# Time-mix recurrence restructured, values taken from PSUM

## The diff under test

The intermediate tiles of the recurrence are fewer: one difference `dk` between key and decayed running maximum, from which ScalarE makes all three exponentials; keys, values and receptance stay in PSUM, where VectorE and ScalarE read them. VectorE makes the product of decayed weight and value (`evb`) from PSUM. A chunk is alive for five steps. The layer norm's scaling is on ScalarE, the router takes the normed tile before its gain and bias, and the loops are unrolled. The shifted copy of `ei` is stored from the same tile by four DMAs, one for each sequence. The semaphores of the stage are freed behind it.

```diff
@@ -156,12 +160,16 @@
         late = sb("late", [P, LATE])
         r_w = late[:, 0:16].rearrange("p (k e) -> p k e", e=E)
         mu = late[:, 16:22].rearrange("p (i k) -> p i k", k=KD)
-        g1, b1, wd, u_c = (late[:, 22 + 2 * i:24 + 2 * i] for i in range(4))
...
-                            nc.gpsimd.memset(w_pad[:], 0.0)
-                            for j in range(BG):
-                                pool.drain()
-                                nc.gpsimd.affine_select(out=keep[:], in_=keep[:], compare_op=ALU.not_equal, fill=0.0,
-                                                        base=-(j * S + S - 1), pattern=[[0, 1]], channel_multiplier=1)
+                            nc.gpsimd.memset(zero_rows[:], 0.0)
+                            nc.gpsimd.memset(w_tab[:], 0.0)
+                            for k in range(KD):
+                                nc.gpsimd.tensor_scalar(r_wg[:, k], r_w[:, k], g2_c[:, k:k + 1], None, ALU.mult)
                             pool.wait_ge(wneg_done, 1)
+                            nc.gpsimd.memset(e_top[:], E_TOP)
+                            nc.gpsimd.memset(r_low[:], R_LOW)
+                            nc.gpsimd.tensor_tensor(e_room[:], wexp[:], u_c, ALU.subtract)
+                            pool.drain()
+                            nc.gpsimd.tensor_scalar(e_room[:], e_room[:], E_TOP, None, ALU.add)
                             for k in range(KD):
-                                nc.gpsimd.tensor_scalar(w_pad[:, k], w_pad[:, k], wneg[:, k:k + 1], None, ALU.add)
+                                nc.gpsimd.tensor_scalar(w_tab[:, k], w_tab[:, k], wneg[:, k:k + 1], None, ALU.add)
                             pool.drain()
-                            nc.gpsimd.memset(w_pad[:, :, :, 0:1], NEG)
+                            nc.gpsimd.memset(w_tab[:].rearrange("p k (j s) -> p (k j) s", s=S)[:, :, 0:1], NEG)
                         else:
...
+            z_in = yb("z_in", [P, 2, D])
+            xn = yb("xn", [P, 2, KD, BG, SP1])
+            pp, dk, e1b, e2b, e_in, evb, num, den, rw = (yb(n, [P, 2, D]) for n in (
+                "pp", "dk", "e1b", "e2b", "e_in", "evb", "num", "den", "rw"))
...
+            bK, bV0, bV1, bR, bZ, bX, bE, bL = banks
+            bV = (bV0, bV1)
...
+            OUT_PER = 16 * (1 + BG)
...
-
-                    def body(s):
-                        d = s.back(5, G)
-                        if d:
-                            sp.wait_ge(po_ei, d.n + 1)
-                            sp.dma_start(rows_e[bass.ds(d.n * P, P), D:2 * D], ei[:, d.slot]).then_inc(ei_out[d.slot], 16)
-                            sp.wait_ge(ac_sh, d.n + 1)
-                            sp.dma_start(rows_e[bass.ds(d.n * P + 1, P), 0:D], ei_shift[:, d.slot]).then_inc(ei_out[d.slot], 16)
-                    sweep(sp, YSTEPS, YPEEL, NY, body, YTAIL)
+                    for n in range(G):
+                        sp.wait_ge(po_ei, n + 1)
+                        sp.dma_start(rows_e[n * P:(n + 1) * P, D:2 * D], ei[:, n % 2]).then_inc(ei_out[n % 2], 16)
+                        for j in range(BG):
+                            r = n * P + j * S
+                            sp.dma_start(rows_e[r + 1:r + S, 0:D], ei[j * S:j * S + S - 1, n % 2]).then_inc(ei_out[n % 2], 16)
                     sp.wait_ge(zero_out, 16)
-                    for i in range(NY):
-                        sp.wait_ge(ei_out[i], 32 * G // NY)
+                    for i in range(2):
+                        sp.wait_ge(ei_out[i], OUT_PER * G // 2)
+                    nc.gpsimd.memset(xn[:, :, :, :, 0:1], 0.0)
+                    nc.gpsimd.memset(dk[:].rearrange("p r (q s) -> p (r q) s", s=S)[:, :, 0:1], -NEG)
+                    nc.gpsimd.memset(aa[:, :, 0:1], 0.0)
+                    nc.gpsimd.memset(bb[:, :, 0:1], 0.0).then_inc(po_set, 1)
 
...
+                    def rstd3(n):
+                        r = rs3[:, n % 2]
+                        pool.wait_ge(dv_mv, n + 1)
+                        need(pool, ac_z3, n - 1)
+                        nc.gpsimd.tensor_scalar(r[:, 0:1], mv3[:, n % 2, 1:2], EPS, None, ALU.add)
+                        pool.drain()
+                        nc.gpsimd.tensor_tensor(r[:, 1:2], r[:, 0:1], eps_pow[:], ALU.pow)
+                        pool.drain()
+                        nc.gpsimd.tensor_scalar(r[:, 2:3], mv3[:, n % 2, 0:1], -1.0, r[:, 1:2], ALU.mult, ALU.mult).then_inc(po_r3, 1)
+
+                    def numerator(n):
+                        pool.wait_ge(dv_ev, n + 1)
+                        nc.gpsimd.tensor_tensor(num[:, n % 2], num[:, n % 2], aa[:, n % 2, 0:D], ALU.add).then_inc(po_num, 1)
+
+                    def normed(n):
+                        pool.wait_ge(ac_z3, n + 1)
+                        need(pool, ei_out[n % 2], n // 2 * OUT_PER)
+                        nc.gpsimd.tensor_tensor(ei[:, n % 2], z3[:, n % 2], g2, ALU.mult)
+                        pool.drain()
+                        nc.gpsimd.tensor_tensor(ei[:, n % 2], ei[:, n % 2], b2, ALU.add).then_inc(po_ei, 1)
+                    for s in range(G + 5):
+                        w, g = live(s - 2), live(s - 4)
+                        if g is not None:
+                            rstd3(g)
+                        if w is not None:
+                            numerator(w)
+                        if g is not None:
+                            normed(g)
+                        if s == 0:
+                            routing_constants()
 
...
+                    def keys(n):
+                        pe.wait_ge(ac_xn, n + 1)
+                        need(pe, dv_dk, n)
+                        product(n, 0, bK).then_inc(pe_k, 1)
+
+                    def values(n):
+                        need(pe, dv_ev, n - 1)
+                        product(n, 1, bV[n % 2]).then_inc(pe_v, 1)
+
+                    def receptance(n):
+                        need(pe, dv_den2, n)
+                        product(n, 2, bR).then_inc(pe_r, 1)
+
+                    def normed_T(n):
+                        pe.wait_ge(ac_z3, n + 1)
+                        need(pe, ac_zT, n)
+                        for k in range(KD):
+                            last = nc.tensor.transpose(bE[:, k * P:(k + 1) * P], z3[:, n % 2, k * P:(k + 1) * P], ident[:])
+                        last.then_inc(pe_e, 1)
...
+                    for s in range(1, G + 5):
+                        a, b, x, g = live(s), live(s - 1), live(s - 3), live(s - 4)
+                        if b is not None:
+                            keys(b)
+                        if g is not None:
+                            normed_T(g)
+                        if x is not None:
+                            project(x)
+                        if a is not None:
+                            turned(a)
+                        if b is not None:
+                            values(b)
+                            receptance(b)
+                        if g is not None:
+                            router(g)
 
...
+                    def norm_out(n):
+                        act.wait_ge(po_r3, n + 1)
+                        need(act, pe_e, n - 1)
+                        need(act, po_ei, n - 1)
+                        nc.scalar.activation(z3[:, n % 2], a_x2[:, n], ACT.Identity, bias=rs3[:, n % 2, 2:3],
+                                             scale=rs3[:, n % 2, 1:2]).then_inc(ac_z3, 1)
+
...
+                    def exponents(n):
+                        act.wait_ge(dv_dk, n + 1)
+                        need(act, dv_aa, n - 1)
+                        nc.scalar.activation(e1b[:, n % 2], dk[:, n % 2], ACT.Relu)
+                        nc.scalar.activation(e2b[:, n % 2], dk[:, n % 2], ACT.Relu, scale=-1.0)
+                        act.drain()
+                        nc.scalar.activation(e1b[:, n % 2], e1b[:, n % 2], ACT.Exp, scale=-1.0)
+                        nc.scalar.activation(e2b[:, n % 2], e2b[:, n % 2], ACT.Exp, scale=-1.0).then_inc(ac_eb, 1)
+                        need(act, dv_den, n - 1)
+                        for k in range(KD):
+                            nc.scalar.activation(e_in[:, n % 2, k * P:(k + 1) * P], dk[:, n % 2, k * P:(k + 1) * P],
+                                                 ACT.Relu, bias=e_room[:, k:k + 1], scale=-1.0)
+                        act.drain()
+                        nc.scalar.activation(e_in[:, n % 2], e_in[:, n % 2], ACT.Exp, bias=e_top[:], scale=-1.0).then_inc(ac_e, 1)
+
+                    def gate_exp(n):
+                        act.wait_ge(pe_r, n + 1)
+                        nc.scalar.activation(bR[:, 0:D], bR[:, 0:D], ACT.Relu, bias=r_low[:])
+                        act.drain()
+                        nc.scalar.activation(bR[:, 0:D], bR[:, 0:D], ACT.Exp, bias=r_low[:], scale=-1.0).then_inc(ac_er, 1)
+                    copy_in(0)
+                    scaled_in(0)
+                    copy_in(1)
+                    for s in range(1, G + 5):
+                        a, b, g = live(s), live(s - 1), live(s - 4)
```

(179 more changed lines are left out.)

280 lines of the change are left out of this document (43 added, 237 removed).

## The program it belongs to

```python
xn = _ln(x, ln1_g, ln1_b); xx = _shift(xn)
xk = xn * tm_mu_k + xx * (1.0 - tm_mu_k)       # xv, xr alike
k = xk @ Wk; v = xv @ Wv; r = jax.nn.sigmoid(xr @ Wr)
w = -jnp.exp(time_decay); u = time_first
def step(carry, kv_t):
    aa, bb, pp = carry
    kt, vt = kv_t
    qq = jnp.maximum(pp, u + kt)
    e1 = jnp.exp(pp - qq)
    e2 = jnp.exp(u + kt - qq)
    wkv_t = (e1 * aa + e2 * vt) / (e1 * bb + e2)
    qq2 = jnp.maximum(pp + w, kt)
    e1b = jnp.exp(pp + w - qq2)
    e2b = jnp.exp(kt - qq2)
    return ((e1b * aa + e2b * vt, e1b * bb + e2b, qq2), wkv_t)
x = x + r * wkv @ Wo
ei = _ln(x, ln2_g, ln2_b)
probs = jax.nn.softmax(ei @ router_w, axis=-1)  # then top 2 of 8 experts
exx = _shift(ei)                                # the experts read ei and exx
```

## Baseline

| | before |
|---|---|
| median of 3 runs | 1066.73 us |
| profiled execution, its own time | 1065.21 us |
| its span in the trace | 1063.5 us |
| PE busy over the span | 904.8 us (85%) |
| DVE | 483.2 us (45%) |
| ACT | 282.3 us (27%) |
| POOL | 347.7 us (33%) |

### Its profile

One profiled execution on the slowest core, in us unless ns is written; L12 is line 12 of the kernel. 1 busy time (PEld: TensorE's weight loads), 2 busy tenths in 40 slices (PEclk: granted clock), 3 DMA queues, 4 the chain that ended last, 5 costly groups with the idle time before them and its releaser, 6 DMA issues. The chain is left out here.

```text
span 1063.5 us, 20237 instructions
## 1 busy us (share of the span) xinstructions
PE 904.8 (85%) x6690; PEld 818.2 (77%) x6691; DVE 483.2 (45%) x1173; ACT 282.3 (27%) x648; POOL 347.7 (33%) x585
## 2 busy tenths in 40 slices
PE   6899969877773239999999599997799999999994
PEld 4566649766762139999998599996689999999994
DVE  2345435999999645555554333334411111111113
ACT  1233324344432015454543111111011111111110
POOL 1664543767767422332320422222110100100005
PEclk8999989899895559999999799999899999999998
DMA  9888819100000025222221111101099898899815
GB/s 347 290 280 301 274 45 378 25 31 20 25 26 30 20 80 164 84 80 82 82 81 43 57 40 31 45 30 39 29 337 336 297 323 312 323 307 321 314 52 163
DMA packets 98094, 163.37 MB, mean 154 GB/s; under 512 B 10313, under 2 KB 76362, under 8 KB 95850
## 3 DMA queue, kind: packets, MB, share of 16 engines
q1 hardware_dynamic: 85730, 120.84, 32.7%
q0 software_dynamic: 6528, 19.54, 7.1%
q10 hardware_dynamic: 5776, 22.22, 5.2%
HBM read 146.06 MB, written 16.52 MB: 153 GB/s over the span
## 5 line engine op out<-in xcount | busy, mean ns | idle before, releaser
L1280 PEld LDWEIGHTS bank<-zT_f,we 128*128 128x128 f32 x1472 | 167.8, 192 | 2.5 <-issue 0.7
L1280 PE MATMUL bank<-zT_f,we 128*128 128x128 f32 x1472 | 168.3, 276 | 0.8 <-ACT zT_f L1568 0.5
L1297 DVE TENSOR_TENSOR hT_f<-bank,act_g 128x512 f32<-128x512 f32 x78 | 53.8, 691 | 229.2 <-PE bank L1280 209.5
L1289 ACT ACTIVATE act_g<-bank 128x512 f32<-128x512 f32 x78 | 46.6, 597 | 322.0 <-PE bank L1280 322.0
L1280 PE MATMUL bank<-zT_c,a_x 128*128 128x128 f32 x1024 | 122.0, 282 | 0.3 <-PEq L952 0.3
L1280 PEld LDWEIGHTS bank<-zT_c,a_x 128*128 128x128 f32 x1024 | 119.8, 198 | 0.8 <-issue 0.7
L736 PE MATMUL bank<-xn,mixed_w 128*128 128x128 f32 x768 | 100.8, 294 | 5.4 <-DVE r_lim L893 4.5
L736 PEld LDWEIGHTS bank<-xn,mixed_w 128*128 128x128 f32 x768 | 98.6, 209 | 7.5 <-DVE r_lim L893 5.3
L1304 PE MATMUL bank<-we,hT_f 128*128 128x256 f32 x368 | 83.2, 380 | 0.0
L1157 PE MATMUL bank<-xk,wk_e 128*128 128x128 f32 x624 | 77.4, 278 | 0.3 <-DVE hT L1219 0.2
L1157 PEld LDWEIGHTS bank<-xk,wk_e 128*128 128x128 f32 x624 | 74.0, 195 | 0.9 <-DVE xr L1211 0.5
(11 more groups left out here) (229 smaller groups left out, 1405.9 us busy)
## 6 DMA issues: line engine op xcount, KB each, us to landing
we<-in_W_dram SPq DMA_DIRECT2D x69, 1024.0 KB, 7.3
ctx_sb<-in_ctx_n_dram ACTq DMA_DIRECT2D x16, 1152.0 KB, 7.3
kT<-in_ctx_t_dram SPq DMA_DIRECT2D x16, 1028.0 KB, 8.9
rows_y<-y SPq DMA_DIRECT2D x39, 128.0 KB
ewk_sb<-in_eWk_dram SPq DMA_DIRECT2D x1, 4096.0 KB, 14.1
ewv_sb<-in_eWv_dram SPq DMA_DIRECT2D x1, 4096.0 KB
rows_f<-yr ACTq DMA_DIRECT2D x23, 128.0 KB, 6.0
ewr_sb<-in_eWr_dram SPq DMA_DIRECT2D x1, 2048.0 KB, 19.1
```

The lines of the kernel that those rows point to most:

```text
L1280: last = nc.tensor.matmul(bank[half][:, f * P:(f + 1) * P], w12[:, i, k, col0:col0 + P], zT[:, k], start=k == 0, stop=k == KD - 1)
L1289: nc.scalar.activation(act_g[:, half], bU[half][:], ACT.Gelu).then_inc(self.ac_g, 1)
L1297: nc.vector.tensor_tensor(hT[:, parity, half * HH:(half + 1) * HH].rearrange("p f t -> p (f t)"), bG[half][:], act_g[:, half], ALU.mult).t ...
```

## A guess before measuring

VectorE, with TensorE near its limit, bounds the time-mix stage: first chunk at 166 us, sixteen steps of 8.7 to 305, about 13 behind, end near 318 instead of 355; 1066.7 - 37 = 1030 us, range 1018 to 1045.

## On the chip

The edit saved 4.0% of the run time.

The changed kernel takes 1023.43 us (median of 4 runs, 1021.79 to 1025.3); the ratio to the kernel before is 0.9601, 95% interval 0.9576 to 0.9627, so 43 us less. The profiled execution took 1025.3 us, its span is 1023.6.

A forecast was written before the change was run, and what follows sets the result against it.

The forecast's parts named there:

- VectorE sets the pace: Time-mix stage before the change: VectorE has almost no idle time, so a chunk costs about 10.6 us.
- 8.4 us of VectorE work after the change: VectorE's operations for one chunk of the changed time-mix stage, from reciprocal to tiny operations, add up to 8.4 us.
- handovers make it 8.7: Handovers between in-order programs in the time-mix stage add something to each chunk, giving 8.7 us, 1.9 less than before.
- TensorE comes close to the limit: Time-mix stage: TensorE's work stays, estimated at 8.1 to 8.9 us a chunk, so it too is near the limit.
- A pipeline two steps shorter: Time-mix stage: two steps fewer give the rest of the 37 us gain, beside about 28 from shorter steps.
- The store and barrier: End of the time-mix stage: with the last chunk's projection, residual, moments, norm, transpose and router they take about 13 us.
- The rival: Time-mix steps: VectorE waits for ScalarE's five exponent passes, 12.3 us a step, 1088 us in all; slower given 0.03.

## Looking back

### Why the prediction was right

The prediction was 1030 us (1018 to 1045) with an expected gain of 37 us; measured are 1023.4 and 43. Direction and mechanism held, while two terms of the sum were mis-sized and partly made up for each other, which is luck. The prediction's sum was 166 us for the start, 139 for sixteen steps and 13 behind them, 318 for the end of the stage; the trace has 171.6 to the first reciprocal, 119.2 for the fifteen steps to the last, and 21.5 from there to the routing, 312.4.

- "VectorE sets the pace, about 10.6 us a chunk": right. The sixteen reciprocals of the kernel before start 10.69 us apart on average, with hardly any idle time of VectorE between (11.02 us for the full steps, leaving out the short first and last).
- "8.4 us of VectorE work after the change, handovers make it 8.7": this term failed in size. The steps are 7.95 us, 2.74 shorter instead of 1.9, which is 41 us over fifteen steps instead of 28. The work itself is 8.2 us by the records, near the 8.4, but two errors of half a microsecond cancel in it. The prediction charged up to 1.17 us for the value scan, its time in the kernel before, and it takes 0.69; it charged 0.43 for the denominator's addition, and that takes 0.95, as it did before (0.94). The handovers, for which 0.3 us was added, cost almost nothing: VectorE waits 0.16 us in every second step for the router's product. The full steps are even 0.1 us shorter than the sum of their records, before (11.02 against 11.14) and after (8.11 against 8.20), as passes in a row overlap: one starts 0.34 us behind the other, not 0.42. The short first and last steps bring the mean down to 7.95.
- The main cause of the gain is thus that VectorE's program for one chunk is shorter: its records add up to 2.94 us less, and the full steps are 2.91 us shorter. It is shorter in two ways. It has fewer passes: 2.4 us of operations went and 0.8 came. And 1.3 us came off operations that stayed, which the prediction allowed for only in part. That VectorE's program is the limit was shown by lengthening it: one pass more in each chunk raised the time from 1023.4 to 1028.2 us, and GpSimd additions of no use to anyone, which doubled one VectorE pass from 0.41 to 0.82 us on average, raised it to 1036.3, of which the steps are 6.4 us; the rest is in good part GpSimd's own delay behind the last chunks.
- The price of an operation depends on GpSimd. With the denominator's addition moved to a moment when GpSimd is idle it took 0.40 instead of 0.95 us. The Trainium skill says the same in its "GPSIMD Engine Reference", section "1. Specifications": GpSimd shares its SBUF interfaces with VectorE and contends with VectorE instructions that have two SBUF inputs. The traces agree: of the operations beside the added GpSimd work only the one with two SBUF inputs grew. GpSimd's nine wide operations a chunk became three, and the value scan, with two SBUF inputs in both kernels, went from 1.17 to 0.69; in the kernel before it took 0.68 too in the last chunk, when no wide GpSimd operation ran beside it. How much of the shortening of the two operations that now read PSUM is due to this was not tried apart.
- "TensorE comes close to the limit": right, though its work was estimated at 8.1 to 8.9 us a chunk and it was busy for 7.0 (88% of the steps). With 0.4 us of transposes more in each chunk the kernel took 1026.0 us, 2.6 more, and VectorE waited for the router's product by 0.5 to 0.6 us in every second step instead of 0.16. With VectorE relieved by 0.5 us a chunk, only about 2 us were won by the medians (1021.6), as TensorE's chain then set every second step; two of those four executions took 1018.1 and 1019.2 us, so without disturbance it may be more. The change stopped at the point where both engines are nearly even.
- "A pipeline two steps shorter": right, and worth 9.5 us at its front, the first reciprocal coming 11.7 us behind the first product instead of 21.2. At its rear nothing came of it: from the last reciprocal to the last logits it takes 13.3 us, 12.6 before.
- "The store and barrier take part of about 13 us behind the last step": failed; from the last reciprocal to the routing it is 21.5 us. From the last logits to the routing 8.2 us pass, where it was 0.6. With the four shifted stores of 31 rows replaced by one of 128 (and the zero rows inside a chunk left out) the gap was 2.7 us and the kernel took 1020.2. The stores moved at 23 GB/s, a DMA share of 0.07. The Trainium skill's "DMA: Bandwidth & Descriptors", section "Why a DMA increments its semaphore by 16 and not by 1", says that a transfer is spread over the largest number of engines up to 16 that divides its slowest dimension on both sides; for 31 rows that is one, and the trace agrees. During the steps this was nearly hidden, a chunk's stores needing about 6 of 7.95 us: GpSimd waited for them only twice between 200 and 290 us, 3.4 us in all. Behind the last chunk they lie on the path.
- The rival, VectorE waiting in every step for ScalarE's five exponent passes, did not come about: no wait of VectorE for ScalarE shows between 200 and 290 us. ScalarE was busy for 5.2 us a chunk (78.2 of 120 us), and the exponents of a chunk are made while VectorE works on its reciprocal and on the older chunk.
- What the change is named after, the product of decayed weight and value on VectorE from PSUM, has no part in the gain that can be measured. With ScalarE's copy of the values and GpSimd's product put back the kernel took 1022.2 us, against 1023.4. Steps of 7.9 and 8.2 us in turn became steps of 6.9 and 9.0: the short ones have a pass and a drain less and a denominator's addition of 0.42 us, and in the long ones VectorE waits for TensorE.

### What to carry to other kernels

Where an in-order engine never idles, price the new program of that engine operation by operation, and take for each operation the time that it has under the load that the other engines will put on it, not the one of the old kernel: a GpSimd that does less makes VectorE's passes over two SBUF tiles cheaper. When the first limit is removed, look how far behind the second is; here it was a few tenths of a microsecond at most, and two different reliefs of VectorE gave 1.2 and 1.8 us by the medians, where 0.33 and 0.5 us a chunk in sixteen chunks would be 5 and 8. Look at the last store ahead of a barrier separately: a transfer that is slow and hidden in every step is in the open behind the last one, and four stores of 31 rows made it cost 6 us.

### What the runs showed of the hardware

- A VectorE addition of 128 x 256 f32 from two SBUF tiles took 0.40 us with GpSimd idle and 0.95 beside a GpSimd addition of the same size. A scan over two SBUF tiles took 0.68 and 1.17 us. The addition with one operand in PSUM (0.36), the bn_stats of one SBUF tile (0.43) and the reciprocal (1.75) took the same with and without GpSimd at work.
- Stores of 31 rows of 1 KB ran at 23 to 25 GB/s, with a DMA share of 0.07; the store of 128 rows in the same place ran at 131 GB/s, with 0.39.
- The steps fell into a rhythm of two: 7.9 and 8.2 us in the changed kernel, 6.9 and 8.98 with the product moved to GpSimd. The mean decides, and a single step read from such a timeline misleads.
